# Two batches' query projections in one pass, every second step of a gated cross-attention and mixture-of-experts kernel

## The diff under test

Batches 0 and 1 keep their own query projections. From batch 2 on, every even step transposes the rows of two batches side by side into one bank (four transposes), and one activation copies both. The next step, an odd one, projects both batches at once (224 columns instead of 112 for each weight), and two activations copy both results into a ring of four batches. So the odd steps have no `turn_x`, and the even ones no `project_q` and no `copy_q`. GpSimd normalises the rows one step earlier; waits on the counters are renumbered by `nth`.

```diff
--- before.py
+++ after.py
@@ -132,13 +132,13 @@
         prob = [late.take(KR, H, TQ) for _ in range(PRING)]
         half = late.take(KR, HB, TQ // 2)
         vs = [late.take(KR, H, HR * D) for _ in range(VRING)]
-        qs = [late.take(P, G, TQ) for _ in range(2)]
+        qs = late.take(P, 4, G, TQ)
         oT = late.take(P, G, TQ)
         zeros = late.take(P, E)
 
         early = Region(work[:, 0:FC * CH * 2])
         xn = [early.take(TQ, E) for _ in range(2)]
-        xnT = early.take(P, EC, TQ)
+        xnT = early.take(P, EC, 2, TQ)
         bvb = early.take(KR, E)
         bob = early.take(TQ, E)
         st1, mv1 = early.take(TQ, B, 6), early.take(TQ, B, 2)
@@ -242,6 +242,10 @@
         gathered = [sem(f"gathered{b}") for b in range(B)]
         comb1, comb2, out_stored = sem("comb1"), sem("comb2"), sem("out_stored")
 
+        def nth(b):
+
+            return b + 1 if b < 2 else b // 2 + 2
+
         def has(b, lo=0, hi=B - 1):
             return lo <= b <= hi
 
@@ -391,20 +395,23 @@
                                       stop=(kt == KT - 1 and r == HR - 1), tile_position=(0, 32 * j), skip_group_check=True)
                 last.then_inc(pv_done, 1)
 
-            def turn_x(b):
+            def turn_x(b, r=0):
                 pe.wait_ge(xn_ready, b + 1)
                 if b == 0:
                     pe.wait_ge(cst_in, 16)
-                wait(pe, qs_sb, b)
+                wait(pe, qs_sb, nth(b - r - 1))
+                wait(pe, xn2T_sb, b - r - 4)
                 for c in range(EC):
-                    last = nc.tensor.transpose(J[1][:, c * TQ:(c + 1) * TQ], xn[b % 2][:, c * P:(c + 1) * P], ident[0:TQ, 0:TQ])
+                    last = nc.tensor.transpose(J[1][:, (r * EC + c) * TQ:(r * EC + c + 1) * TQ], xn[b % 2][:, c * P:(c + 1) * P], ident[0:TQ, 0:TQ])
                 last.then_inc(xnT_ps, 1)
 
             def turn_xn2(b):
                 pe.wait_ge(xn2_ready, b + 1)
-                pe.wait_ge(xnT_sb, min(b + 5, B))
-                if b + 5 > B:
-                    wait(pe, xn2T_sb, b)
+                if b % 2 == 0 and b + 4 < B:
+                    pe.wait_ge(xnT_sb, nth(b + 4))
+                else:
+                    pe.wait_ge(qs_sb, nth(min(b + 3, B - 1)))
+                wait(pe, xn2T_sb, b)
                 for c in range(EC):
                     last = nc.tensor.transpose(J[1][:, c * TQ:(c + 1) * TQ], xn2[:, b, c * P:(c + 1) * P], ident[0:TQ, 0:TQ])
                 last.then_inc(xn2T_ps, 1)
@@ -429,11 +436,12 @@
             def project_q(b):
                 if b == 0:
                     pe.wait_ge(wq_in, 16)
-                pe.wait_ge(xnT_sb, b + 1)
+                pe.wait_ge(xnT_sb, nth(b))
                 wait(pe, xn2T_sb, b - 3)
+                n = 1 if b < 2 else 2
                 for g in range(G):
                     for c in range(EC):
-                        last = mm(J[1][:, g * TQ:(g + 1) * TQ], wq_s[:, c, g * P:(g + 1) * P], xnT[:, c, :],
+                        last = mm(J[1][:, g * n * TQ:(g + 1) * n * TQ], wq_s[:, c, g * P:(g + 1) * P], xnT[:, c, 0:n, :],
                                   start=(c == 0), stop=(c == EC - 1))
                 last.then_inc(q_ps, 1)
 
@@ -531,7 +539,7 @@
                     project_k(nxt, 1)
                 if has(b - 1):
                     values(b - 1, 2)
-                if has(nxt):
+                if nxt == 1 or (b % 2 == 1 and has(nxt)):
                     project_q(nxt)
                 if has(b):
                     scores(b, 2)
@@ -542,8 +550,9 @@
                     values(b, 0)
                 if has(b - 1):
                     project_o(b - 1)
-                if has(b + 2):
-                    turn_x(b + 2)
+                if b % 2 == 0 and has(b + 2):
+                    turn_x(b + 2, 0)
+                    turn_x(b + 3, 1)
 
             def drain(b):
                 turn_xn2(b - 3)
@@ -665,9 +674,11 @@
                 nc.scalar.activation(prob[n % PRING][:, HA:H, :], prob[n % PRING][:, HA:H, :], ACT.Exp).then_inc(expb_done, 1)
 
             def copy_xnT(b):
-                act.wait_ge(xnT_ps, b + 1)
-                wait(act, q_ps, b)
-                nc.scalar.activation(xnT, J[1][:, 0:EC * TQ].rearrange("p (c t) -> p c t", c=EC), ACT.Copy).then_inc(xnT_sb, 1)
+                n = 1 if b < 2 else 2
+                act.wait_ge(xnT_ps, b + n)
+                wait(act, q_ps, nth(b - 1))
+                nc.scalar.activation(xnT[:, :, 0:n, :].rearrange("p c r t -> p r c t"),
+                                     J[1][:, 0:n * EC * TQ].rearrange("p (r c t) -> p r c t", r=n, c=EC), ACT.Copy).then_inc(xnT_sb, 1)
 
             def copy_xn2T(b):
                 act.wait_ge(xn2T_ps, b + 1)
@@ -684,11 +695,12 @@
                 nc.scalar.activation(oT, O[:, 0:G * TQ].rearrange("p (g q) -> p g q", g=G), ACT.Copy).then_inc(oT_ready, 1)
 
             def copy_q(b):
-                act.wait_ge(q_ps, b + 1)
-                wait(act, qbd_ready, G * (b - 1))
+                act.wait_ge(q_ps, nth(b))
+                wait(act, qbd_ready, G * (b - 2))
+                n = 1 if b < 2 else 2
                 for g in range(G):
-                    last = nc.scalar.activation(qs[b % 2][:, g, :], J[1][:, g * TQ:(g + 1) * TQ], ACT.Identity,
-                                                bias=bq4[:, g:g + 1], scale=1.0 / D ** 0.5)
+                    last = nc.scalar.activation(qs[:, b % 4:b % 4 + n, g, :], J[1][:, g * n * TQ:(g + 1) * n * TQ].rearrange("p (r t) -> p r t", r=n),
+                                                ACT.Identity, bias=bq4[:, g:g + 1], scale=1.0 / D ** 0.5)
                 last.then_inc(qs_sb, 1)
 
             def step(b):
@@ -711,11 +723,11 @@
                     copy_oT(b - 1)
                 if b == B:
                     first_gelu()
-                if has(nxt):
+                if nxt < 2 or (b % 2 == 1 and has(nxt)):
                     copy_q(nxt)
                 if has(b):
                     exps(b, 2)
-                if has(b + 2):
+                if b == -1 or (b % 2 == 0 and has(b + 2)):
                     copy_xnT(b + 2)
 
             def shared_gelu(n, par):
@@ -734,7 +746,7 @@
                 act.wait_ge(v_sb, 2 * B)
                 act.wait_ge(xbo_ready, B)
                 act.wait_ge(xn_ready, B)
-                act.wait_ge(q_ps, B)
+                act.wait_ge(q_ps, nth(B - 1))
                 act.wait_ge(xnT_ps, B)
                 shared_gelu(0, 0)
                 nc.scalar.activation(warm, mhalf, ACT.Exp)
@@ -1083,10 +1095,10 @@
                                         ).then_inc(half_done, 1)
 
             def block_q(b):
-                pool.wait_ge(qs_sb, b + 1)
+                pool.wait_ge(qs_sb, nth(b))
                 wait(pool, qk_done, KT * (b - 1))
                 for g in range(G):
-                    nc.gpsimd.tensor_tensor(qbd[b % 2][:, g, :, :], qs[b % 2][:, g, :].unsqueeze(1).to_broadcast([P, HR, TQ]),
+                    nc.gpsimd.tensor_tensor(qbd[b % 2][:, g, :, :], qs[:, b % 4, g, :].unsqueeze(1).to_broadcast([P, HR, TQ]),
                                             const("headmask").unsqueeze(2).to_broadcast([P, HR, TQ]), ALU.mult).then_inc(qbd_ready, 1)
 
             def normalise_x2(b):
@@ -1097,11 +1109,14 @@
 
             def step(b):
                 nxt = b + 1
-                if b >= 0 and has(b + 2):
-                    if b in (2, 6, 10):
-                        pool.wait_ge(rstd1_ready, (b + 2) // 4 + 1)
-                    pool.wait_ge(xnT_ps, b + 1)
-                    normalise(b + 2, b % 2)
+                if b == 0:
+                    pool.wait_ge(xnT_ps, 1)
+                    normalise(2, 0)
+                if b >= 0 and has(b + 3):
+                    if b in (1, 5, 9):
+                        pool.wait_ge(rstd1_ready, (b + 3) // 4 + 1)
+                    pool.wait_ge(xnT_ps, b + 2)
+                    normalise(b + 3, (b + 1) % 2)
                 if has(b - 3):
                     pool.wait_ge(xn2_ready, b - 2)
                     nc.gpsimd.tensor_tensor(xall[:, b - 3, :], x2[(b - 3) % 2], b2b, ALU.add).then_inc(b2_added, 1)
```

## The computation

```python
# per batch b: x [112, 256], ctx [375, 256]
q = (layernorm(x) @ Wq + bq)                  # what the change regroups
k, v = split(ctx @ Wkv + bkv)
scores = einsum('bhqd,bhkd->bhqk', q, k) / sqrt(16)
attn = softmax(scores, axis=2)                # over the 112 queries, for each key
x = x + tanh(g_xattn) * ((attn @ v) @ Wo + bo)
x = x + tanh(g_ffn) * moe(layernorm(x))       # shared expert + top 2 of 8
```

## The kernel as it stood

| what | value |
|---|---|
| runs of the kernel before | 642.09, 635.83, 642.36 us (median 642.09) |
| the profiled execution, its own time | 637.9 us |
| its span in the profile | 636.3 us |
| mean granted TensorE clock | 0.991 |
| busy share: PE / PE weight load / VectorE / ScalarE / GpSimd | 94% / 78% / 45% / 52% / 38% |

### Its profile

How to read it: one execution, slowest core, us unless ns; L and a number is a source line. 1 busy time by engine, 2 the same in 40 slices (tenths; PEclk the granted TensorE clock), 3 DMA queues, 4 the chain that set the end, 5 groups by cost and what they waited for, 6 DMA issues and landing times.

```text
span 636.3 us, 15659 instructions
## 1 busy us (share of the span) xinstructions
PE 599.6 (94%) x5224; PEld 498.3 (78%) x5225; DVE 283.2 (45%) x590; ACT 333.0 (52%) x1317; POOL 243.0 (38%) x331
## 2 busy tenths in 40 slices
PE   3788999999999998898999999999999999999997
PEld 2556666666666666787889999999999999998895
DVE  1799999999999996844000000000000000000082
ACT  2588898899889995532133333333333333332130
POOL 3366877777776764647700000000000000003771
PEclk9899999999999998899999999999999999999999
DMA  8524244444454400086335555555545555421351
GB/s 216 132 85 140 77 134 132 134 146 153 163 176 164 152 21 2 3 294 213 107 110 179 205 183 173 173 174 197 190 173 173 174 194 193 173 92 48 92 173 51
DMA packets 46341, 91.68 MB, mean 144 GB/s; under 512 B 4997, under 2 KB 32594, under 8 KB 41682
## 3 DMA queue, kind: packets, MB, share of 16 engines
q1 hardware_dynamic: 42416, 83.31, 39.5%
q0 software_dynamic: 3072, 7.34, 3.9%
q10 hardware_dynamic: 802, 0.36, 0.2%
HBM read 66.10 MB, written 24.90 MB: 143 GB/s over the span
## 4 chain that ended last, share of the span: by engine, by line
PE 49%; POOL 5%; issue 2%; DVE 2%; ACT 1%; DMA 1%; POOLq 0%; DVEq 0%; ACTq 0%
PE bank L593 20%; PE bank L606 19%; PE bank L479 6%; POOL W L1141 5%; PE bank L470 2%; PE bank L584 1%; ACT work L725 1%; DMA W<-y_d,slot_y 0%; DVE xall L1000 0%; PE bank L389 0%; DMA y_d<-work 0%; PE bank L460 0%; ACT L725 0%; POOLq L73 0%; PE bank L494 0%
## 5 line engine op out<-in xcount | busy, mean ns | idle before, releaser
L661 ACT ACTIVATE W<-bank,work 125x112 f32<-125x112 f32 x384 | 130.0, 364 | 38.3 <-DVE work L817 38.3
L1141 POOL DMA_INDIRECT W<-y_d,slot_y x32 | 31.2, 976 | 271.6 <-DMA y_d<-work 262.2
L593 PE MATMUL bank<-work,W 128*128 128x128 f32 x1120 | 130.8, 275 | 0.0
L593 PEld LDWEIGHTS bank<-work,W 128*128 128x128 f32 x1120 | 127.9, 192 | 0.1
L606 PE MATMUL bank<-W,work 128*128 x560 | 126.5, 379 | 0.0
L1010 DVE TENSOR_TENSOR work<-bank,b_s 128x256 f32<-128x256 f32 x35 | 14.8, 424 | 240.6 <-PE bank L606 240.6
L760 ACT ACTIVATE work<-bank,b_s 128x128 f32<-128x128 f32 x280 | 80.0, 368 | 73.8 <-PE bank L593 73.8
L606 PEld LDWEIGHTS bank<-W,work 128*128 128x128 f32 x560 | 103.8, 190 | 12.7
L661 ACT ACTIVATION_READ_ACCUMULATOR W<-bank,work 125x1 f32 x384 | 83.1, 216 | 0.0
L1073 POOL TENSOR_TENSOR W<-W,work 125x128 f32<-125x128 f32 x96 | 37.1, 408 | 69.0 <-DVE work L831 69.0
L375 PE MATMUL bank<-W 32*125 32x224 f32 x768 | 51.4, 382 | 11.3 <-ACT W L661 11.3
(11 more groups left out here) (113 smaller groups left out, 731.4 us busy)
## 6 DMA issues: line engine op xcount, KB each, us to landing
W<-in_w SPq DMA_DIRECT2D x35, 1024.0 KB, 4.8
slots_d<-W SPq DMA_DIRECT2D x7, 1408.0 KB, 7.3
W<-in_w SPq DMA_DIRECT2D x32, 256.0 KB, 4.3
W<-in_ctxT SPq DMA_DIRECT2D x16, 375.0 KB, 3.4
slots_d<-W SPq DMA_DIRECT2D x3, 1536.0 KB, 7.5
work<-slots_d SPq DMA_DIRECT2D x35, 128.0 KB, 2.0
y_d<-work SPq DMA_DIRECT2D x35, 128.0 KB, 1.7
WS<-in_ws SPq DMA_DIRECT2D x4, 512.0 KB, 5.0
```

The source lines that it names most:

```text
L593: last = mm(Hp[par][:, f // 4, (f % 4) * P:(f % 4 + 1) * P], W1[par][:, c * FF + f * P:c * FF + (f + 1) * P], xT[par][:, c, :], start=(c = ...
L661: last = nc.scalar.activation(prob[n % PRING][:, h, :], S[:, h // 4, (h % 4) * TQ:(h % 4 + 1) * TQ], ACT.Exp, bias=mx[n % 2][:, h:h + 1], ...
L1141: nc.gpsimd.indirect_dma_start(out=yg[b][k], out_offset=None, in_=y_d, in_offset=bass.IndirectOffsetOnAxis(ap=slot_y[:, b, k:k + 1], axis= ...
```

## Forecast, written ahead of the run

The prediction took the first phase's loop of scores (TensorE), maximum (VectorE) and exponentials (ScalarE) as the bound. Seven pairs of steps at 0.3 + 0.1 us add about 3 us; it forecast 644 us, range 638 to 649.

## Timing with the edit

The kernel now needs 0.81% more time.

| | before | after |
|---|---|---|
| median of 19 runs each | 639.28 us (635.83 to 644.16) | 645.6 us (641.1 to 648.58) |
| ratio | | 1.0081 (95% interval 1.0054 to 1.0107) |
| profiled execution, its own time / span | 637.9 / 636.3 us | 648.58 / 646.9 us |
| its mean granted clock | 0.991 | 0.978 |

The change makes the kernel 0.8% slower, about 5.2 us (0.0081 x 639.28); the means of the runs lie 5.3 us apart, the medians 6.3. The longer series also puts the kernel before lower than the 642.09 us of its first three runs. (One correction to the description above: the second half of K goes to `J[0]`; `J[1]` takes the transposes, the query projection and, at the end of the phase, some of the router's logits.)

A forecast was written before the change was run, and what follows sets the result against it.

The forecast's parts named there:

- What the even steps save pays nothing: First phase, even steps: removing the 1.15 us query projection and the query copy starts neither scores nor exponentials earlier.
- The 224-column projection costs 0.3 us an odd step: First phase, odd steps: projection about 1.75 us against 1.15; of 0.60 more, 0.3 us stays on the loop.
- The doubled transposes are mostly absorbed, 0.1 us stays: First phase, even steps: two further transposes, about 0.3 us, mostly absorbed while the K projection holds TensorE; 0.1 us stays.
- the way to a clearly slower kernel: First phase, seven pairs: no slack absorbs either addition, 7 x (0.60 + 0.36) = 6.7 us, 649 us; slower by over 1%: 0.14.
- The odd steps' missing transposes give nothing: First phase, odd steps: 0.36 us of transposes removed, counted as nothing because VectorE's list is about as full as TensorE's.
- The sum of about 3 us: First phase, seven pairs of steps: 7 x (0.3 + 0.1) = about 3 us more for the whole kernel.
- The predicted 644 us: Whole kernel after the change: 644 us, range 638 to 649, with chance 0.80 for within 1%.

## Afterwards

### Why the forecast time held, and its sum did not

The measured 0.8% (5.2 us) has three parts: 2.1 us from the 224-column projection in front of the third tile's scores, 1.1 us from one VectorE copy that came to wait for GpSimd, and about 2 us from a lower granted TensorE clock (0.9839 in the mean against 0.9875). The last goes away with the copy's wait: with only that copy moved to where GpSimd is idle, the changed kernel had a median of 640.23 us in place of 645.6 and a mean 3.1 us lower, its mean clock was that of the kernel before (0.9875), and its mean time was 2.0 us above it, the projection's share alone.

- *What the even steps save pays nothing.* Right. The prediction said that the scores behind the removed projection wait for ScalarE, and the exponentials for the maximum. After the change this interval is 4.67 us in even steps, as before; TensorE's gap in front of the scores grew from 0.20 to 1.27 us.
- *The 224-column projection costs 0.3 us an odd step.* Right in kind, slightly small: 1.78 us against 1.15 (1.75 had been estimated), and the interval from the second tile's scores to the third's grew by 0.38. With the projections alone paired, the scores of two steps took 29.43 us against 29.13.
- *The doubled transposes are mostly absorbed, 0.1 us stays.* They cost 0.19 us and the next interval gave 0.19 back. With the transposes alone paired, two steps took 29.14 us, as before. So the way to a clearly slower kernel that the prediction feared (no slack absorbs either addition, 6.7 us) did not occur, though the total of 5.2 us comes near it.
- *The odd steps' missing transposes give nothing.* Not quite: that interval fell by 0.16 us, and 0.10 came back in the next. The net per pair is 0.31 us against the 0.4 forecast.
- *The sum of about 3 us.* This step failed. It was seven times a steady pair of steps and nothing else: 2.8 forecast, 2.1 measured, and 5.2 in all. Not in it was the fourth step, where VectorE's list holds a copy of 112x112 that no other step has. Before, it was issued just as GpSimd passed from one instruction to the next and took 0.15 us (that GpSimd instruction took 1.21 us in place of 1.13); after, it was issued 0.47 us into GpSimd's work and took 1.47, so the next scores came 1.1 us late. The prediction had checked which engine ends each wait in a steady step, not whether a single instruction elsewhere kept its place between those of another engine. The Trainium skill, "SBUF — State Buffer", section "Who interferes with whom", states that VectorE and GpSimd share one pair of ports under an exclusive lock, which VectorE's copies and casts take when they run in a mode with two ports, and that whoever issues first has it for the whole instruction while the other is blocked. By that rule such a copy issued behind a running GpSimd instruction waits for its end; the trace agrees, 1.47 us beside a busy GpSimd and 0.154 us beside an idle one, and goes further, as the copy issued at 68.91 us also waited for the instruction that GpSimd began at 69.17.
- *The clock was left out.* The prediction has no term for it. Time falls by 5.6 us for each 0.01 of mean granted clock. Without the waiting copy it was often high: before reached 0.99 in 16 of 44 runs, the change with the copy moved in 6 of 10, the transposes with the copy moved in 5 of 10. Of the three kernels whose copy waited in the trace, no run of 33 did; on one and the same chip it was 15 of 29 runs against none of 14. Most of the lower clock sits around the end of the first phase and in the routing: 0.83 against 0.94 from 240 to 300 us in the two profiled runs, of which the one after is an extreme. A smaller part lies at 38 to 42 us, ahead of the copy, and is not the change's: the kernel before with a delay much later, in its ninth step, has it too.
- *The predicted 644 us* came near 645.6 by luck. It is below the 645 us that the median of three runs, 642.09, and the sum of 3 us give, and the prediction does not say what it starts from. Over 19 runs the kernel before has 639.28 us, and from there the sum gives 642.3. The difference, not the time, was what the steps were about, and it was under-sized: 3 against 5.2.

What stays open is how one wait of 1.1 us in the fourth step lowers the clock some 180 us later. A pure delay of that size in the kernel before, in the fourth or the ninth step, cost 1.2 and 1.1 us in its interval, and 3 of 20 such runs reached 0.99: fewer than the 7 of 25 of the kernel before on the same chip, more than none, and too few to tell. Whether it is the wait itself or only the changed place of the work is open with it. A shift of all later work by as much is not enough as a cause: the change with the copy moved starts the last scores of its first phase 1.8 us late (256.71 us against 254.88) and keeps the clock.

### What to carry to other kernels

Batching two small matmul groups into one pays only where the engine that gets lighter ends a wait; here the saving fell in front of scores that already waited 0.20 us for ScalarE, and in the other step the projection grew by 0.63 us, more than the same wait of 0.20 could take in. After a change of the order of work, look also for single instructions outside the steady loop whose duration grew (here 0.15 to 1.47 us), above all VectorE copies beside a busy GpSimd. And compare runs at equal granted clock before a difference of one per cent is put down to the code.

### What was not expected of the hardware

A VectorE copy of 112x112 elements took 1.46 to 1.47 us in the three traces in which it was issued in the midst of GpSimd's work, and did not get in between two GpSimd instructions that followed on one another. It took 0.15 us in the other five: in two of them GpSimd was idle, and in three the copy was issued just as GpSimd passed to its next instruction, which then took 1.20 to 1.21 us in place of 1.13. The mean granted clock of the same program varied from 0.979 to 0.994 between executions, and with it the time from about 645 to 636 us; in the three kernels whose copy waited in the trace, no run of 33 reached 0.99.
